# Cross-attention and routed feed-forward: small vector operations placed one by one, and the attention result stored by head

**Profiler page.** The page is one execution under the profiler, slowest core; times in us unless marked ns, Lnnn a source line. Parts: engine busy times, 40 slices in busy tenths (PEclk is TensorE's granted clock), DMA queues, the critical chain, the costliest instruction groups (busy, mean ns, idle before and its releaser), DMA issues.

```text
span 1634.8 us, 31256 instructions
## 1 busy us (share of the span) xinstructions
PE 1557.9 (95%) x8962; PEld 1386.7 (85%) x8962; DVE 1205.9 (74%) x2784; ACT 973.7 (60%) x2365; POOL 1000.8 (61%) x1140
## 2 busy tenths in 40 slices
PE   7999999999999999999999999999999999998797
PEld 6889888888888888888888888888888888887797
DVE  6786877868686877868686877868686877764777
ACT  4766665656566665656566665656566665554474
POOL 4674765666565765666565765666565766656342
PEclk9999999999999999999999999999999999999799
DMA  7454011100111011100111011110111011113023
GB/s 161 90 98 88 29 42 41 40 29 33 40 38 42 20 40 40 40 30 32 40 38 42 20 40 40 40 32 30 40 38 43 19 40 40 41 33 121 22 64 101
DMA packets 67377, 77.78 MB, mean 48 GB/s; under 512 B 19392, under 2 KB 57008, under 8 KB 67328
## 3 DMA queue, kind: packets, MB, share of 16 engines
q1 hardware_dynamic: 65184, 73.01, 15.7%
q0 software_dynamic: 2144, 4.16, 0.8%
HBM read 63.24 MB, written 13.91 MB: 47 GB/s over the span
## 4 chain that ended last, share of the span: by engine, by line
PE 71%; DVE 17%; issue 8%; POOL 3%; ACT 1%; POOLq 0%; DVEq 0%; DMA 0%; SPq 0%; ACTq 0%
PE turned L661 15%; PE S L623 7%; PE S L625 7%; PE S L624 7%; PE Ups L644 7%; PE Ups L646 6%; PE Ups L645 6%; PE misc L693 6%; DVE small L1093 5%; DVE pT_lo L1070 4%; PE misc L676 3%; DVE pick L1174 2%; PE Ups L820 1%; PE turned L801 1%; POOL probs L553 1%
## 5 line engine op out<-in xcount | busy, mean ns | idle before, releaser
L925 ACT ACTIVATE probs<-S,small 128x500 f32<-128x500 f32 x672 | 451.5, 676 | 537.5 <-DVE small L1095 534.0
L553 POOL TENSOR_SCALAR probs<-probs,small 128x500 f32<-128x500 f32 x672 | 449.9, 687 | 497.7 <-DVE small L1082 486.3
L1070 DVE TENSOR_TENSOR pT_lo<-turned,pT_hi 125x512 fp32r<-125x512 f32 x672 | 440.8, 684 | 156.8 <-ACT pT_hi L939 149.5
L1093 DVE TENSOR_REDUCE small<-S 128x1 f32<-128x500 f32 x672 | 437.5, 675 | 145.6 <-PE S L625 143.6
L939 ACT ACTIVATE pT_hi<-turned 125x512 fp32r<-125x512 f32 x672 | 378.2, 604 | 39.8 <-PE turned L661 37.3
L661 PEld LDWEIGHTS turned<-ident,probs 128*125 128x125 f32 x2688 | 338.0, 187 | 74.0 <-POOL probs L553 48.8
L661 PE MATMUL turned<-ident,probs 128*125 128x128 f32 x2688 | 361.1, 278 | 41.0 <-DVE pT_lo L1070 20.6
L644 PE MATMUL Ups<-pT_hi,ctx_hi 125*128 125x512 f32 (+1 forms) x768 | 286.1, 372 | 5.6 <-POOL ctx_lo L408 2.0
L623 PE MATMUL S<-ctxT_hi,A_hi 128*128 128x500 f32 x672 | 279.5, 416 | 2.3 <-POOL A_lo L408 2.3
L646 PE MATMUL Ups<-pT_hi,ctx_lo 125*128 125x512 f32 (+1 forms) x768 | 281.0, 366 | 0.0
L645 PE MATMUL Ups<-pT_lo,ctx_hi 125*128 125x512 f32 (+1 forms) x768 | 279.7, 364 | 0.0
(11 more groups left out here) (183 smaller groups left out, 1670.9 us busy)
## 6 DMA issues: line engine op xcount, KB each, us to landing
raw<-ctxT SPq DMA_DIRECT2D x32, 750.0 KB
raw<-ctx SPq DMA_DIRECT2D x32, 750.0 KB
x_by_rank<-template SPq DMA_DIRECT2D x14, 516.0 KB, 8.4
gu_raw<-guT SPq DMA_DIRECT2D x9, 352.0 KB, 5.3
xs<-x_by_rank SPq DMA_DIRECT2D x35, 65.0 KB, 1.9
d_raw<-dT SPq DMA_DIRECT2D x9, 192.0 KB, 5.3
y_back<-y_by_choice SPq DMA_DIRECT2D x4, 256.0 KB, 3.9
x_res<-x_tok SPq DMA_DIRECT2D x16, 56.0 KB, 3.8
```

Of the source, the lines that this page charges most:

```text
L553: nc.gpsimd.tensor_scalar(pr[:, c], pr[:, c], rec_sum[:, n % 2:n % 2 + 1], 1.0, ALU.mult, ALU.mult).then_inc(norm_done, 1)
L925: nc.scalar.activation(probs[n % 2][:, t * THIRD:t * THIRD + THIRD], S[:, t, 0:THIRD], ACT.Exp, bias=neg_max[:, n % 2:n % 2 + 1], accum_ou ...
L1070: nc.vector.tensor_tensor(pT_lo[half][:, c, r], turned[q][0:KP, :, :], pT_hi[half][:, c, r].bitcast(F32), ALU.subtract).then_inc(lo_done, 1)
L1093: nc.vector.tensor_reduce(part_max[:, t:t + 1], S[:, t, 0:THIRD], AX.X, ALU.max).then_inc(pmax_done, 1)
```

**Timings so far.**

| what | value |
|---|---|
| median of three runs | 1635.67 us |
| the profiled execution, its span | 1636.76 us, 1634.8 us |
| PE, DVE, ACT, POOL busy | 95%, 74%, 60%, 61% of the span |
| granted TensorE clock, mean | 0.989 of full speed |
| chain that ended last | PE 71%, DVE 17%, issue 8%, POOL 3% |
| one pass of 14 steps, from one L693 to the next (701.60 to 793.48 us) | 91.9 us |
| start of scores of steps 8, 9, 10, 11, 12, 13, 0 in that pass | 707.73, 713.16, 719.05, 726.57, 732.13, 737.68, 743.10 us |
| start of scores of steps 4 and 5, after the four steps 0 to 3 | 768.75, 775.08 us |
| LDWEIGHTS of U for line 693 (128x112), median | 285 ns |
| LDWEIGHTS for the turned tiles, line 661 (128x125), mean | 187 ns |

**Task.**

```python
h = layernorm(x)
q, k, v = h @ Wq.T, ctx @ Wk.T, ctx @ Wv.T        # 16 heads of 64
x = x + (softmax(q @ k.T / 8) @ v) @ Wo.T + bo
h = layernorm(x)                                   # the norm that the change spreads
probs = softmax(h @ gate_w.T)                      # 8 experts
topw, topi = top_k(probs, 2); topw /= topw.sum()   # the router, spread as well
x = x + shared_ffn(h) + sum(topw[j] * expert_ffn[topi[j]](h))
```

**Patch.** U and A_raw are kept by head instead of by query row, so the 112 columns of one head of U stand side by side; the copies out of Ups are cut in two each, since 512 is not a multiple of 56 (head 9 is cut after 8 queries). The small VectorE operations of the norm and the router are no longer blocks at the ends of steps: `beside` places one at a time, at place 0 or 1 (after the first or second maximum of a step), 2 (between the last two pT_lo) or 3 (at the end). GpSimd's Newton steps (`deviation`) move from the start of its step 9 into step 10, behind the split of the context; other stages move a step or more later. The two matmuls that count ranks write into the unused end of the score banks in step 6. One VectorE operation of the norm goes away (the start value of the root is made from r_half). The old blocks can be seen in the kernel above; of the removed lines only some are shown here.

```diff
+CUT, CUT_AT = divmod(HALF_TILES[0] * P, NQ)
...
-            A_raw = sb(early, "A_raw", [P, 2, NQ, HEADS])
+            A_raw = sb(early, "A_raw", [P, 2, HEADS, NQ])
...
-        U = sb(st, "U", [P, 2, ROWS])
+        U = sb(st, "U", [P, HEADS, 2, NQ])
...
-                held(r_var_ready, 2 * q + 2)
+                held(r_var_ready, q + 1)
...
-                if n == 4 and after_two(k):
+                if n == 8 and after_two(k):
                     scatter(k - 2)
                 if n == 5 and not first(k):
                     residual(k - 1)
-                if n == 9 and not first(k):
-                    deviation(k - 1)
-                if n == 10 and not first(k):
+                if n == 12 and not first(k):
                     second_row(k - 1)
-                if n == 12 and not first(k):
+                if n == 13 and not first(k):
...
+                if n == 10 and not first(k):
+                    deviation(k - 1)
...
+                    if n == 6 and t == 0 and after_two(k):
+                        ranks(k - 2, S[0:PT, 0, RANKS:RANKS + E])
+                    if n == 6 and t == 1 and after_two(k):
+                        totals(k - 2, S[0:PT, 1, RANKS:RANKS + E])
...
-                    mm = nc.tensor.matmul(misc[0:PT, 0:D], U_of(h), Fw[:, h, :],
+                    mm = nc.tensor.matmul(misc[0:PT, 0:D], U[:, h, :, :].rearrange("p u q -> p (u q)"), Fw[:, h, :],
...
-                if n == 10 and not first(k):
+                if n == 11 and not first(k):
                     turn_x2(k - 1)
-                if n == 11 and not first(k):
+                if n == 12 and not first(k):
                     logits(k - 1)
-                if n == 1 and after_two(k):
-                    ranks(k - 2)
...
-                nc.scalar.activation(A_raw[:, :, :, j * HPE:j * HPE + HPE].rearrange("p u q h -> p h u q"),
+                nc.scalar.activation(A_raw[:, :, j * HPE:j * HPE + HPE, :].rearrange("p u h q -> p h u q"),
...
-                if n == 11 and not first(k):
+                if n == 12 and not first(k):
                     x2_columns(k - 1)
-                if n == 13 and not first(k):
-                    exponential2(k - 1)
+                if n == 0 and after_two(k):
+                    exponential2(k - 2)
...
-                nc.scalar.activation(U[:, u, HALF_TILES[0] * P:ROWS], Ups[:, 0:HALF_TILES[1] * P],
+                nc.scalar.activation(U[:, CUT, u, CUT_AT:NQ], Ups[:, 0:NQ - CUT_AT], ACT.Copy).then_inc(U_copied[1], 1)
+                nc.scalar.activation(U[:, CUT + 1:HEADS, u, :],
+                                     Ups[:, NQ - CUT_AT:HALF_TILES[1] * P].rearrange("p (h q) -> p h q", q=NQ),
...
-                nc.vector.tensor_copy(U[:, u, 0:HALF_TILES[0] * P], Ups[:]).then_inc(U_copied[0], 1)
+                nc.vector.tensor_copy(U[:, CUT, u, 0:CUT_AT], Ups[:, CUT * NQ:HALF_TILES[0] * P]).then_inc(U_copied[0], 1)
+                nc.vector.tensor_copy(U[:, 0:CUT, u, :], Ups[:, 0:CUT * NQ].rearrange("p (h q) -> p h q", q=NQ)
+                                      ).then_inc(U_copied[0], 1)
...
+                        if t < 2:
+                            beside(k, n, t)
...
-                split(k, n, [1, 2])
+                split(k, n, [1])
+                if not beyond(k):
+                    beside(k, n, 2)
+                split(k, n, [2])
...
-                if not first(k) and n in (8, 9, 12, 13):
-                    {8: add_residual, 9: normalise_rows, 12: shift, 13: choose_first}[n](k - 1)
-                if after_two(k) and n < 3:
-                    (choose_second, weigh, slots)[n](k - 2)
...
+                if not beyond(k):
+                    beside(k, n, 3)
+                if beyond(k):
+                    for m in ((0, 1, 2), (3, 4, 5), (6, 7))[n]:
+                        for place in range(4):
+                            beside(k, m, place)
+
+            def beside(k, n, place):
+
+                if n >= 8 and not first(k):
+                    normalise_row(k - 1, n, place)
+                if n < 8 and after_two(k):
+                    route(k - 2, n, place)
+
+            def linked(q, c):
...
+            def normalise_row(q, n, place):
+                if (n, place) == (8, 2):
+                    dve.wait_ge(y_made, q + 1)
+                    dve.wait_ge(res_ready, q + 1)
+                    need(dve, x1_stored, 16 * q)
+                    nc.vector.tensor_tensor(x1_row[:], misc[0:PT, 0:D], x_res[:], ALU.add).then_inc(x1_ready, 1)
+                if (n, place) == (8, 3):
+                    dve.wait_ge(x1_ready, q + 1)
+                    dve.sem_inc(dve_held, 1)
+                    nc.vector.bn_stats(r_stats[:], x1_row[:]).then_inc(chain, 1)
+                if (n, place) == (9, 1):
+                    linked(q, 1)
+                    dve.sem_inc(dve_held, 1)
+                    nc.vector.bn_aggr(r_mv[:], r_stats[:]).then_inc(chain, 1)
+                if (n, place) == (9, 2):
+                    linked(q, 2)
+                    nc.vector.tensor_scalar(r_half[:], r_mv[:, 1:2], EPS, -0.5, ALU.add, ALU.mult).then_inc(chain, 1)
+                if (n, place) == (9, 3):
+                    linked(q, 3)
+                    nc.vector.tensor_scalar(r_bits[:].bitcast(I32), r_half[:].bitcast(I32), 1, None, ALU.arith_shift_right).then_inc(chain, 1)
+                if (n, place) == (10, 0):
+                    linked(q, 4)
+                    nc.vector.tensor_scalar(r_rstd[:].bitcast(I32), r_bits[:].bitcast(I32), -1.0, float(0x1EF759DF), ALU.mult,
+                                            ALU.add).then_inc(r_var_ready, 1)
+                if (n, place) == (11, 1):
+                    dve.wait_ge(r_rstd_ready, NEWTON * q + NEWTON)
+                    need(dve, xs_sent, 32 * q)
+                    if isinstance(q, int) and q == 0:
+                        dve.wait_ge(tables_ready, 6)
+                    nc.vector.tensor_scalar(xw[:, 0, 0:D], x1_row[:], r_mv[:, 0:1], r_rstd[:, 0:1], ALU.subtract,
+                                            ALU.mult).then_inc(x2_ready, 1)
+                if (n, place) == (13, 2):
+                    dve.wait_ge(logit_made, q + 1)
+                    nc.vector.tensor_reduce(r_negmax[:], misc[0:PT, LGAT:LGAT + E], AX.X, ALU.max, negate=True).then_inc(shift_ready, 1)
+            def route(q, n, place):
+                if (n, place) == (0, 2):
+                    dve.wait_ge(exp2_done, q + 1)
+                    nc.vector.reciprocal(r_rec[:], r_sum[:]).then_inc(chain, 1)
+                if (n, place) == (0, 3):
+                    linked(q, 5)
+                    nc.vector.tensor_scalar(prob[:], r_exp[:], r_rec[:, 0:1], None, ALU.mult).then_inc(chain, 1)
+                if (n, place) == (1, 1):
+                    linked(q, 6)
+                    nc.vector.tensor_reduce(tops[:, 0:1], prob[:], AX.X, ALU.max).then_inc(chain, 1)
+                if (n, place) == (1, 2):
+                    linked(q, 7)
+                    nc.vector.scalar_tensor_tensor(out=best[:], in0=prob[:], scalar=tops[:, 0:1], in1=prefer[:],
+                                                   op0=ALU.is_equal, op1=ALU.mult).then_inc(chain, 1)
+                if (n, place) == (1, 3):
+                    linked(q, 8)
+                    nc.vector.tensor_reduce(place_of[:], best[:], AX.X, ALU.max).then_inc(chain, 1)
+                if (n, place) == (2, 1):
+                    linked(q, 9)
+                    nc.vector.tensor_scalar(sel12[:, 0, :], best[:], place_of[:, 0:1], None, ALU.is_equal).then_inc(chain, 1)
+                if (n, place) == (2, 2):
+                    linked(q, 10)
+                    nc.vector.scalar_tensor_tensor(out=rest[:], in0=sel12[:, 0, :], scalar=-2.0, in1=prob[:],
+                                                   op0=ALU.mult, op1=ALU.add).then_inc(chain, 1)
+                if (n, place) == (2, 3):
+                    linked(q, 11)
+                    nc.vector.tensor_reduce(tops[:, 1:2], rest[:], AX.X, ALU.max).then_inc(chain, 1)
+                if (n, place) == (3, 1):
+                    linked(q, 12)
+                    nc.vector.scalar_tensor_tensor(out=best[:], in0=rest[:], scalar=tops[:, 1:2], in1=prefer[:],
+                                                   op0=ALU.is_equal, op1=ALU.mult).then_inc(chain, 1)
+                if (n, place) == (3, 2):
+                    linked(q, 13)
+                    nc.vector.tensor_reduce(place_of[:], best[:], AX.X, ALU.max).then_inc(chain, 1)
+                if (n, place) == (3, 3):
+                    linked(q, 14)
+                    nc.vector.tensor_scalar(sel12[:, 1, :], best[:], place_of[:, 0:1], None, ALU.is_equal).then_inc(chain, 1)
+                if (n, place) == (4, 1):
+                    linked(q, 15)
+                    nc.vector.tensor_tensor(sel[:], sel12[:, 0, :], sel12[:, 1, :], ALU.add).then_inc(sel_ready, 1)
+                if (n, place) == (4, 2):
```

(117 more changed lines are left out.)

**Predicted.** The prediction took TensorE to bound most loop steps, an undisturbed step taking 5.44 us. It summed 42 + 28 + 12 - 12 = 70 us saved, so 1566 us, range 1540 to 1594.

**Effect.** Run time went down by 3.3%.

The changed kernel takes 1580.44 us (median of four runs, 1579.73 to 1584.13) against 1636.22 us for the kernel before; the ratio is 0.9665, with a 95% interval from 0.9647 to 0.9684. That is 55.8 us less, and 14 us more than the 1566 us of the prediction.

A forecast was written before the change was run, and what follows sets the result against it.

The forecast's parts named there:

- steps 0 to 3: Loop steps with blocks of small VectorE operations, 3.0 us over: spreading them gives back 0.5 to 1 us, about 12 in sum.
- The output matmuls: 32 pieces per pass with U's columns contiguous: 6.14 us falls to 3.5, saving 2.6 a pass, 42 us in all.
- The Newton steps of GpSimd: Steps 9 and 10: moving Newton behind the split gives back about 1.8 us a pass, 28 us in all.
- The extra copies and the operations between the maxima: Cost against the gain: four additional U copies per pass, 0.15 to 0.2 us each, and operations between maxima; 8 to 14 us.
- The way to the other side: Narrow operations beside GpSimd's splits and scalings held 2 us in five or six steps, unhidden: about 1650 us; slower given 0.02.

**Why the prediction was right on the time and wrong on steps 0 to 3.**

The change brought 55.8 us (1636.22 to 1580.44), forecast were 70, with 1566 us in a range from 1540 to 1594. The main cause of the gain is that the weights of the output matmuls are contiguous. The kernel before with the storage by head alone took 1597.1 us against 1636.9, and the changed kernel with only U's columns put apart again took 1623.2 against 1580.4. That the sum came within 14 us of the result is in part luck: steps 0 to 3 came out 28 us worse than forecast, while most of the 12 us that were set against the gain for copies and small operations were not lost, and steps 5 and 6 gave back 4 us that the sum did not have.

- **The output matmuls, forecast 2.6 us a pass and 42 us in all: right.** The 32 pieces went from 6.14 to 3.49 us, the weight load from 285 to 177 ns, and step 7 from 11.56 to 8.92 us. All of it was on the path, as forecast, since TensorE has nothing else in its order there: with the storage alone the six steps behind it stayed at 35.5 us against 35.4. The Trainium skill, page "SBUF — State Buffer", section "Door 1: The DMA port swizzle", says that reads which cross to a new 16-byte line each time pay a penalty. Here the columns lay 64 bytes apart, and the trace agrees, with 285 ns against 177.
- **The Newton steps of GpSimd, forecast 28 us back in steps 9 and 10: about right in the sum, with a loss that was not forecast.** Steps 9 and 10 gave back 2.53 us a pass, more than the 1.8 forecast. With two of three Newton steps left out of the kernel before, the time fell by 28.2 us and step 10 from 7.54 to 5.55, so they were the excess of step 10. Step 9 stayed at 5.88 there, so the 0.43 us that it gave back have another cause, which no run isolates. The place chosen for the Newton steps, between the high and the low part of the context split, puts 5.2 us between the two parts instead of 2.0, and TensorE waits for the low part in step 12, which rose by 0.72 us. Net about 1.8 us a pass.
- **Steps 0 to 3, where the blocks of small VectorE operations were spread, forecast about 12 us back in sum: wrong, in sign.** This is the step that failed. The mechanism had been named: a narrow operation is held while GpSimd works, and the first `best` (112x8 elements, in step 1) would meet the split of the context. But its price was set at up to 2 us with 1.3 of it hidden, and the sum still took 0.5 to 1 us a pass as gained. Nearly nothing was hidden. `best` takes 2.9 us, as it begins 0.5 us behind the start of a 3.4 us instruction and waits for its end, and step 1 takes 7.80 us; with `best` and the maximum over it placed in step 2, `best` took 0.22 us, step 1 5.43, and the kernel 1546.6 us instead of 1580.4. So of 2.7 us of hold 2.4 were lost. In that kernel the later `rest` (112x8 too) took 1.8 us instead of 0.28 in five passes, and `best` 0.66 instead of 0.22; step 2 was 2.1 us longer in them. The four steps together went from 25.67 to 27.08 us in most passes, about 16 us over the loop.
- **What the blocks had cost was read only in part.** They cost 3.0 us a pass, and the prediction named one held operation in them, the two-column multiply of 2.03 us. A second, the product `pick` (112x16), took 1.99 us beside the split of A. Both are short in the changed kernel, 0.22 and 0.17 us. So the change gave back two holds of 2 us and made one of 2.9 in their place, and a shorter one of `rest` behind it.
- **What follows from the hold was not seen: the clock.** TensorE stands idle for 2.1 us until the pT_lo (low part of a turned tile) behind `best` has come, and after 12 of 14 such gaps its granted clock goes to half. The next step is then 7.52 us long instead of 5.44: 1.58 us for matmuls at half pace, and 0.50 since `rest`, now late, is held beside the split of A. That is 2.08 us each time, 25 us in all, nearly twice the 14 us by which the forecast was short. With `best` moved, one fall was left in the loop. The mean clock was 0.977 in the changed kernel and 0.987 there, against 0.989 before.
- **The extra copies and the operations between the maxima, forecast 8 to 14 us against: too much.** The kernel before with only the storage changed shows about 2.5 us for its four extra copies (between nothing and 4.6). Steps 0, 4, 8, 9 and 10, with up to three small operations between the large ones, lie at 5.43 to 5.45 us (6.33 with a projection), so these were hidden. The only cost of this kind is 0.21 us in step 6, where the counting of ranks stands ahead of the scores, and step 5 gave back 0.32.
- **The way to the other side,** five or six operations held 2 us each and none of it hidden, did not come. Two were held long, `best` (2.9 us) and `rest` (1.2 us on average); the others of steps 0 to 3 took 0.14 to 0.51 us in the median.

On the hold: the Trainium skill, page "SBUF — State Buffer", section "SBUF: two separate sides", says that VectorE and GpSimd share one pair of SBUF ports as an exclusive lock held for the whole instruction, taken by VectorE operations with two SBUF inputs or in a two-port mode. The trace agrees in the ends: `best` ended at 641.80 us and GpSimd's split at 641.77, `rest` in the kernel with `best` moved at 715.80 and the split at 715.79, `pick` before the change at 762.62 and 762.58. The maxima and pT_lo, which read the accumulators, ran at their 0.68 us beside such splits.

**What to carry to other kernels.**

Look at the distance between the columns of a matmul's weights first: where TensorE had nothing else to do, loads of 285 ns instead of 177 made each piece 192 ns instead of 109, and all of that was lost; a layout for the weights may be worth two extra copies on other engines. When small VectorE operations are spread out, choose the place of each by what GpSimd executes at that moment, not by room on VectorE alone; put those that read two SBUF operands, as `best`, `rest` and `pick` do, where GpSimd waits, and those that reduce or read the accumulators beside its long instructions. A wait of 2 us on TensorE can cost twice its length if the granted clock falls behind it, so read the clock in windows after each gap.

**What was not expected of the hardware.**

- Twelve of 14 gaps of 2.1 us of TensorE were followed by half clock (matmuls of 500 columns 0.41 us apart instead of 0.23). Of the 1.64 us gaps in the kernel with `best` moved, one of five was. None of the 13 gaps of 1.3 us in the loop of the kernel before was. Why two of 14 long gaps escape is open.
- Whether a narrow operation is held hangs on a few tenths of a microsecond: `rest` took 0.28 us when it began 0.35 us before GpSimd's split and 1.79 us when it began 0.30 us behind, and one kernel has passes of both kinds.
- ScalarE's copy of the projected queries, 448 columns, took 985 ns when it wrote at a distance of 16 elements and 568 ns when it wrote in rows.
